# First cross attention: a quarter of its mask applied by GpSimd; maxima rows issued by SyncE; output copies moved in ScalarE's order; earlier gathers in the second cross; rotary weights prepared without TensorE

**Profiler page.** How to read it: one execution, slowest core, us unless ns; L and a number is a source line. 1 busy time by engine, 2 the same in 40 slices (tenths; PEclk the granted TensorE clock), 3 DMA queues, 4 the chain that set the end, 5 groups by cost and what they waited for, 6 DMA issues and landing times. The chain is left out here.

```text
span 1649.1 us, 44211 instructions
## 1 busy us (share of the span) xinstructions
PE 1381.9 (84%) x15744; PEld 1100.1 (67%) x15744; DVE 1138.1 (69%) x4095; ACT 798.6 (48%) x1969; POOL 743.5 (45%) x1085
## 2 busy tenths in 40 slices
PE   1688888847999997968999999999854787866998
PEld 0466666735666665946778777778643666656998
DVE  5567766478888754658887878877545666656777
ACT  1355554634555543415565556565432665543332
POOL 3776774145444311136666666666436444230000
PEclk9899999867999997979999999999975999967999
DMA  4423331036555410010000000000005444200000
GB/s 124 124 79 89 100 89 36 2 114 180 153 159 166 147 39 1 1 39 2 2 1 2 2 2 2 2 1 2 2 7 137 131 128 129 60 1 4 17 16 16
DMA packets 79768, 95.17 MB, mean 58 GB/s; under 512 B 11281, under 2 KB 70993, under 8 KB 74200
## 3 DMA queue, kind: packets, MB, share of 16 engines
q1 hardware_dynamic: 72488, 90.13, 18.9%
q10 hardware_dynamic: 7088, 2.51, 0.6%
HBM read 70.10 MB, written 21.00 MB: 55 GB/s over the span
## 5 line engine op out<-in xcount | busy, mean ns | idle before, releaser
L1233 POOL TENSOR_TENSOR rot_qk<-rot_turns 128x512 f32<-128x512 f32 x128 | 163.8, 1280 | 160.9 <-DVE rot_turns L1354 157.9
L602 ACT ACTIVATE cross_expT<-cross_scoreB 128x512 f32<-128x512 f32 x256 | 151.5, 600 | 131.6 <-PE cross_scoreB L792 117.9
L723 DVE CUSTOM_DVE_ANT_0 self_seen<-self_scoreA,v_causal 128x128 bf16<-128x128 f32 x512 | 113.5, 281 | 79.4 <-PE self_scoreA L792 79.4
L1271 ACT COPY rot_pT<-rot_turn 128x512 f32<-128x512 f32 x128 | 81.8, 639 | 161.5 <-PE rot_out L1432 156.3
L1224 POOL TENSOR_TENSOR rot_probs<-rot_probs,rot_inv 128x512 f32<-128x512 f32 x128 | 132.9, 1040 | 24.7 <-DVE rot_inv L1317 22.5
L1251 ACT ACTIVATE rot_probs<-rot_score,rot_negmax 128x128 f32<-128x128 f32 x512 | 142.1, 435 | 0.0
L723 DVE CUSTOM_DVE_ANT_0 cross_seen<-cross_scoreA,cross_mask_q 128x128 bf16<-128x128 f32 x512 | 117.4, 286 | 34.6 <-PE cross_scoreA L792 34.6
L716 DVE TENSOR_REDUCE cross_negmax<-cross_scoreA 128x4 f32<-128x512 f32 x128 | 87.5, 688 | 73.1 <-PE cross_scoreA L792 71.3
L1354 DVE TENSOR_TENSOR rot_turns<-rot_proj,v_rope_cos 128x512 f32<-128x512 f32 x128 | 87.8, 686 | 56.0 <-PE rot_proj L1007 55.9
L792 PE MATMUL cross_scoreA<-cross_ks,cross_qs 125*128 125x128 bf16 x1024 | 104.5, 228 | 21.3 <-DMA cross_ks<-mask_scratch 8.3
L505 POOL TENSOR_SCALAR_AFFINE_SELECT self_expT<-self_expT 128x512 f32<-128x512 f32 x128 | 80.4, 634 | 70.9 <-ACT self_expT L602 70.0
(11 more groups left out here) (306 smaller groups left out, 4007.5 us busy)
## 6 DMA issues: line engine op xcount, KB each, us to landing
stack_scratch<-cross_part SPq DMA_DIRECT2D x32, 384.0 KB, 2.6
cross_qs<-stack_scratch SPq DMA_DIRECT2D x64, 192.0 KB
cross_ks<-stack_scratch SPq DMA_DIRECT2D x64, 192.0 KB
stack_scratch<-self_part SPq DMA_DIRECT2D x16, 384.0 KB
self_qs<-stack_scratch SPq DMA_DIRECT2D x32, 192.0 KB
self_ks<-stack_scratch SPq DMA_DIRECT2D x32, 192.0 KB
v_w_up<-in_L_ffn_up_weights SPq DMA_DIRECT2D x9, 512.0 KB, 6.7
v_w_down<-in_L_ffn_down_weights SPq DMA_DIRECT2D x9, 512.0 KB, 7.5
```

The source lines that it names most:

```text
L602: act.activation(expT[:, j % 4, :], scoreB[j % 2][:], ACT.Exp).then_inc(exp_done, 1)
L723: dve.tensor_tensor_reduce(seen[:, (8 * k + u) % 3, i, :], scoreA[u % 2][:, i * S:(i + 1) * S], hidden, -1.0, 3e38, ALU.add, ALU.min, to[: ...
L1233: pool.tensor_tensor(qk[:, n % 2, u % 2, u // 2], turns[:, i % 2, 0], turns[:, i % 2, 1, ::-1, :], ALU.add).then_inc(rotated, 1)
L1271: act.copy(pT[:, un % 2, :], turnb[:]).then_inc(pT_ready, 1)
```

**Old kernel.**

| | us |
|---|---|
| time, median of 3 | 1643.57 |
| the profiled execution's own time | 1650.84 |
| its span | 1649.1 |
| TensorE busy (PE), share | 1381.9, 84% |
| VectorE (DVE) | 1138.1, 69% |
| ScalarE (ACT) | 798.6, 48% |
| GpSimd (POOL) | 743.5, 45% |

**Computes.**

```python
x = x + L0_attn(ln(x))            # causal, 16 heads of 8; values of width 512, gelu, projection
x = x + L0_xattn(ln(x), ctx, mask[B,1,S,S])   # first cross: logits + a full mask, softmax, wo
x = x + L0_ffn(ln(x))             # expansion, butterfly stages, gelu, butterfly, contraction
x = x + L1_attn(ln(x))            # rotary, 16 heads of 64, causal
x = x + L1_xattn(ln(x), ctx, mask[B,1,1,S])   # second cross: logits + one mask row per batch
x = x + L1_ffn(ln(x))             # shared silu expert and 2 of 8 routed gelu experts
# each narrow attention:
logits = einsum('bhqd,bhkd->bhqk', q, k) * 8**-0.5 + mask      # (no scale in self attention)
out = softmax(logits) @ v
```

**Patch.** Six things change together.

- First cross, units j = 0 and 4 of each pair (the first of each batch): no mask product. ScalarE copies the scores to `plain`, GpSimd adds the mask to the copy a unit later, and ScalarE exponentiates the copy behind the exponential of unit j + 2. The raw masks have four buffers instead of two and are loaded a step later.
- The rows of maxima are sent by SyncE instead of ScalarE, in all three attentions: those of the second batch between the gather of queries and that of keys (in the second cross ahead of both gathers), those of the first batch at the end of SyncE's step.
- Second cross: SyncE gathers pair t - 1 in the step in which it writes it, where it was pair t - 2.
- ScalarE's copies of the output bank (and two of the first cross's turned output) come before the exponential of their unit instead of after it.
- The rotary weights: their last row comes spread over 127 partitions by DMA and is subtracted by GpSimd, a whole matrix per step over three steps, where TensorE did half a matrix per step over six.
- Five weight buffers of the first cross share the space of weights that are no longer used.

```diff
-            mraw = sb("mraw", [P, 2, 2, S])
+            mraw = sb("mraw", [P, 4, 2, S])
+            plain = sb("plain", [P, 2, G * S])
...
+        apart = lambda j: masked and j % 4 == 0
...
+            def max_rows(n, b):
+                sp.wait_ge(front_emptied, filled(f"max{b}", n))
+                sp.dma_start(qs[MAXROW:MAXROW + 3, n % LANES, :, b * S:(b + 1) * S], mT[:, n % 2, b, :]).then_inc(
+                    m_rows[b][n % 2], 16)
+
+            def write_parts(n):
+                sp.wait_ge(part3, n + 1)
+                if has(n - 2):
+                    sp.wait_ge(stacked[(n - 2) % LANES], STACKED * ((n - 2) // LANES + 1))
+                sp.dma_start(scratch[n % 2].rearrange("s c d h t -> (d h) (s c) t"),
+                             part[:, n % 2].rearrange("p s c t -> p (s c) t")).then_inc(scr_written[n % 2], 16)
+
+            def lane_free(n):
+                if n < LANES:
+                    set_rows(n)
+                sp.wait_ge(scr_written[n % 2], 16 * (n // 2 + 1))
+                if has(n - LANES):
+                    sp.wait_ge(b_ready, 8 * (n - LANES + 1))
+
             for t in range(STEPS):
-                n = t - 2
-                if has(n):
-                    r = n % LANES
-                    if n < LANES:
-                        set_rows(n)
-                    sp.wait_ge(scr_written[n % 2], 16 * (n // 2 + 1))
-                    if has(n - LANES):
-                        sp.wait_ge(b_ready, 8 * (n - LANES + 1))
-                    stack_queries(n, r)
-                    stack_keys(n, r)
-                n = t - 1
-                if has(n):
-                    sp.wait_ge(part3, n + 1)
-                    if has(n - 2):
-                        sp.wait_ge(stacked[(n - 2) % LANES], STACKED * ((n - 2) // LANES + 1))
-                    sp.dma_start(scratch[n % 2].rearrange("s c d h t -> (d h) (s c) t"),
-                                 part[:, n % 2].rearrange("p s c t -> p (s c) t")).then_inc(scr_written[n % 2], 16)
+
+                if kind == "cross1":
+                    if has(t - 1):
+                        write_parts(t - 1)
+                else:
+                    if has(t - 2):
+                        lane_free(t - 2)
+                        stack_queries(t - 2, (t - 2) % LANES)
+                    if has(t - 4):
+                        max_rows(t - 4, 1)
+                    if has(t - 2):
+                        stack_keys(t - 2, (t - 2) % LANES)
+                    if has(t - 1):
+                        write_parts(t - 1)
                 if cross and t and has(t + 1):
                     if has(t - 3):
                         sp.wait_ge(front_filled, filled("v0", t - 3))
                     load_ctx(t + 1)
+                if kind == "cross1":
+                    if has(t - 4):
+                        max_rows(t - 4, 1)
+                    if has(t - 1):
+                        lane_free(t - 1)
+                        stack_queries(t - 1, (t - 1) % LANES)
+                        stack_keys(t - 1, (t - 1) % LANES)
+                n = t - 2
+                if masked and has(n):
+                    if has(n - 4):
+                        sp.wait_ge(added, 2 * (n - 3))
+                    sp.dma_start(mraw[:, n % 4], a["mask_k"][:, 2 * n:2 * n + 2, :]).then_inc(mask_loaded[n % 4], 16)
                 n = t - 1
                 if masked and has(n):
-                    if has(n - 2):
-                        sp.wait_ge(mask_split, n - 1)
-                    sp.dma_start(mraw[:, n % 2], a["mask_k"][:, 2 * n:2 * n + 2, :]).then_inc(mask_loaded[n % 2], 16)
                     if has(n - LANES):
                         sp.wait_ge(max_done, MAXES * (n - LANES + 1))
                     sp.dma_start(mask_q[:, n % LANES], a["mask_q"][:, 2 * n:2 * n + 2, :]).then_inc(
                         mask_q_loaded[n % LANES], 16)
+                if has(t - 3):
+                    max_rows(t - 3, 0)
...
                         for i, name in enumerate(LATE):
-                            sp.dma_start(whole_weights(v, i), a[name]).then_inc(late_loaded[i], 16)
+
+                            sp.dma_start(whole_weights(v, i)[0:P - 1], a[name][0:P - 1]).then_inc(late_loaded[i], 16)
+                            sp.dma_start(whole_weights(v, i)[P - 1:P], a["L1_attn_b" + name[1]]).then_inc(late_loaded[i], 16)
                             for half in range(2):
-                                sp.dma_start(bias_half(v, i, half), a["L1_attn_b" + name[1]][:, half * 512:(half + 1) * 512]
-                                             ).then_inc(late_loaded[i], 16)
+                                sp.dma_start(last_spread(v, i, half), a[name][P - 1:P, half * 512:(half + 1) * 512].to_broadcast(
+                                    [P - 1, 512])).then_inc(late_loaded[i], 16)
...
+            def add_mask(n, j):
+                pool.wait_ge(exp_done, 8 * n + j + 1)
+                scores = plain[:, j // 4, :].rearrange("p (h q) -> p h q", h=G)
+                hidden = mraw[:, n % 4, j // 4, :].unsqueeze(1).to_broadcast([P, G, S])
+                pool.tensor_tensor(scores, scores, hidden, ALU.add).then_inc(added, 1)
...
+                    if masked and j % 4 == 1 and has(e):
+                        add_mask(e, j - 1)
...
+                    if u in (1, 3) and masked and late_matrix(t) is not None:
+                        i, half = late_matrix(t), (u - 1) // 2
+                        pool.wait_ge(late_loaded[i], 16 * 4)
+                        pool.tensor_tensor(half_of(i, half)[0:P - 1], half_of(i, half)[0:P - 1], last_spread(v, i, half),
+                                           ALU.subtract).then_inc(less_done, 1)
...
-                act.wait_ge(front_emptied, filled(f"max{b}", n))
-                act.dma_start(qs[MAXROW:MAXROW + 3, n % LANES, :, b * S:(b + 1) * S], mT[:, n % 2, b, :]).then_inc(
-                    m_rows[b][n % 2], 16)
...
+                    if u == 0 and masked and has(t - 6):
+                        copy_onT(t - 6, 1)
+                    if u == 3 and has(t - 5):
+                        copy_out(t - 5, 1)
                     if u == 5 and masked and has(t - 5):
                         copy_onT(t - 5, 0)
+                    if u == 7 and has(t - 4):
+                        copy_out(t - 4, 0)
                     if has(e):
                         i = 8 * e + j
                         act.wait_ge(b_ready, i + 1)
-                        if i >= 4:
-                            act.wait_ge(pv_done, i - 3)
-                        act.activation(expT[:, j % 4, :], scoreB[j % 2][:], ACT.Exp).then_inc(exp_done, 1)
-                    if u == 0 and masked and has(t - 6):
-                        copy_onT(t - 6, 1)
+                        if apart(j):
+                            if i >= 8:
+                                act.wait_ge(late_exp, i // 4 - 1)
+                            act.copy(plain[:, j // 4, :], scoreB[j % 2][:]).then_inc(exp_done, 1)
+                        else:
+                            if i >= 4:
+                                act.wait_ge(pv_done, i - 3)
+                            act.activation(expT[:, j % 4, :], scoreB[j % 2][:], ACT.Exp).then_inc(exp_done, 1)
+                        if masked and j % 4 == 2:
+                            act.wait_ge(added, i // 4 + 1)
+                            if i >= 6:
+                                act.wait_ge(pv_done, i - 5)
+                            act.activation(expT[:, j % 4 - 2, :], plain[:, j // 4, :], ACT.Exp).then_inc(late_exp, 1)
                     if u == 0 and has(t - 3):
                         copy_values(t - 3, 0)
...
-                    if u == 3 and has(t - 5):
-                        copy_out(t - 5, 1)
...
-                    if u == 5 and masked and late_part(t):
-                        name, half = late_part(t)
-                        act.wait_ge(less_done, t - NP)
-                        act.activation(of_part(name, 0, half), lateb[:], ACT.Copy, scale=late_scale[name]).then_inc(highs, 1)
+                    if u in (4, 6) and masked and late_matrix(t) is not None:
+                        i, half = late_matrix(t), (u - 4) // 2
+                        act.wait_ge(less_done, 2 * i + half + 1)
+                        act.activation(of_part(LATE[i], 0, half), half_of(i, half), ACT.Copy, scale=late_scale[LATE[i]]).then_inc(highs, 1)
...
-                    if u == 7 and has(t - 4):
-                        copy_out(t - 4, 0)
...
-                    if u == 7 and masked and late_part(t):
-                        name, half = late_part(t)
-                        dve.wait_ge(highs, t - NP + 1)
-                        dve.scalar_tensor_tensor(of_part(name, 1, half), lateb[:], late_scale[name],
-                                                 of_part(name, 0, half).bitcast(F32), ALU.mult, ALU.subtract).then_inc(lows, 1)
+                    if u in (5, 7) and masked and late_matrix(t) is not None:
```

(63 more changed lines are left out.)

**Effect.** Slower: a run takes 7.3% more time than it did.

The kernel after takes 1761.49 us (median of four, 1760.33 to 1765.43) against 1643.26 us before (median of four): 1.0726 times as long, 95% interval 1.0706 to 1.0745. The profiled execution took 1761.06 us, its span is 1758.5 us.

What follows compares the result with a forecast made beforehand. It took TensorE as the limit in the steady first cross (38.85 of 40 us), and TensorE's wait for ScalarE's output copy elsewhere. Gains summed to 50 us, less some for SyncE losses: 1600 us, range 1580 to 1627.

Steps and rivals of the forecast that it cites:

- the sum: Whole kernel: the gains forecast for the three attentions, the start and the rotary matrices, 50 us before losses at SyncE.
- a gain of 2 us: End of the first cross: rotary matrices take three steps instead of six, counted at 2 us.
- SyncE's queue in order holds things back: SyncE's queue: its order holds back gathers and mask loads; part of the 1665 us case; slower by over 0.2% got 0.07.
- the other side: SyncE's queue and GpSimd's additions cost 1.5 us per step over 48 steps, giving 1665 us; slower by over 0.2%: 0.07.
- 15 us of gain forecast: First cross: 23 us of mask products leave TensorE, part turns into waits for VectorE or the late exponential; 15 us counted.
- far from full: First cross: ScalarE and GpSimd gain 1.2 and 2.3 us of work per step and still stay far from full.
- 23 us forecast: Second cross: shorter TensorE waits for the output copy and the maxima rows, after other dependencies take some back, 23 us.
- issued ahead of the large gathers: Second cross: maxima rows go ahead of the gathers, cutting the 5.0 us in 120 us that TensorE's weight loads waited.
- The 4 us from earlier gathers at the start: Start of the second cross: first scores waited 8.3 us for gathers that now begin a step earlier; 4 us gained.
- Two thirds of both waits: Second cross: of the waits for output copy and maxima rows, other dependencies take back about a third; 23 us counted.
- 6 us forecast: Self attention: the output copy wait, about 19 us over 32 copies, goes, of which a third comes back; 6 us.

**Why the prediction was wrong.**

It said 1600 us (1580 to 1627) and faster with a chance of 0.90. Measured: 1761.49 us, 7.3% slower. The main cause is that the new loads of the rotary weights, in transfers of 127 partitions, kept one DMA engine of sixteen busy and the rest of the core waiting: with the same bytes cut otherwise, some 110 of the 118 us were gone. Even so the forecast would have missed: with the loads recut the kernel took 1651.8 us, 1.0028 of before (1.0010 to 1.0047), where the sum had a gain of 43 us.

- **The main cause was not in the sum.** The step that failed was to count the new preparation of the rotary weights, three steps instead of six, at a gain of 2 us and not to price its transfers. The change loads each matrix in 127 rows and spreads the last row over 127 partitions. In those loads the DMA share was 0.06, one engine of sixteen, and 26 GB/s: 3.1 MB took some 120 us, and in 94 us of that, in two stretches, no compute engine ran an instruction. With the matrix rows cut into 112 and 15 and the last row spread over 128 partitions (the recut loads), the kernel took 1651.8 us instead of 1761.5, at a share of 0.70. In the kernel before, loading the same matrices as 127 and 1 rows alone added 50.1 us (one run). The Trainium skill, "DMA: Bandwidth & Descriptors", section "Why a DMA increments its semaphore by 16 and not by 1", gives the rule: the transfer is split over the largest count up to 16 that divides the slowest dimension of both sides, so that 127 partitions use one engine. The trace agrees: 0.06 is one sixteenth. The count of 127 stood in the diff.
- **"SyncE's queue in order holds things back" was named as the other side, and with GpSimd's additions sized at 1.5 us per step, 1665 us in all.** The steps show a part of that: the first cross went from 14.97 to 16.26 us per step and the second from 11.70 to 12.35, while self attention got shorter. It has no term for the standstill. There the queue passed the delay on, and TensorE waited 80.4 us for a 12 KB row, but it did not make it: with the rows back on ScalarE's queue and the slow loads kept, the kernel took 1751.5 us (one run), as the last gathers, the mask and GpSimd's first subtraction waited for the same loads.
- **First cross: 15 us of gain forecast, 14.4 us of loss measured.** Two terms failed. The time freed on TensorE was put at 1.4 us per step, four mask products of 0.36 us, 23 us in all; it was 0.90 us (busy 14.34 us of each step before, 13.44 after), so 14 us at most. The 0.36 us was the busy time of the products' own records over their count; a record lasts 0.44 us, so the records overlap. And the forecast let a third of the freed time go to waits, where waits took all of it and more: TensorE was busy 33.87 us of 40 instead of 38.85, in steps that had grown. With the loads recut, the masks back on TensorE gave 10.1 us, and the rows back on ScalarE's queue 11.6 us, of which 0.6 us per step lay in the first cross; both gave 23.5 us and a step of 14.71 us instead of 16.23. By the waits, GpSimd's way costs by delaying the split of the maxima (TensorE waited 7.3 us for it in 160 us, with the masks on TensorE only its weight loads did, 0.2) and ScalarE's copy of the turned output (9.7 us, then 4.4). SyncE stood before the rows of maxima for 75.6 of 160 us, which delays the loads issued behind them: ScalarE waited 12.0 us for raw masks and VectorE 7.2 us for stage weights; with the rows on ScalarE's queue 0.5 us and none. That GpSimd and ScalarE stayed far from full was true (21.7 and 23.0 us busy of 40) and no argument: what counts is when a result comes.
- **Second cross: 23 us forecast, 8.0 us lost.** The mechanism of the copy was right: TensorE's wait of 18.9 us in 120 vanished, and single steps ran at 10.6 us. The step that failed was that the rows of maxima would also come sooner, "issued ahead of the large gathers". In the diff that holds of the second batch's rows alone; the first batch's are issued at the end of SyncE's step, behind the gathers. TensorE's wait for rows grew from 3.4 us in 120 to 17.8, once per step. With the loads recut and the rows on ScalarE's queue it fell from 15.6 to 9.7 us and the step from 11.99 to 11.36 us. A part of the wait for the copy then came back (10.2 us), as ScalarE stops for its own issue. What keeps the wait for rows at 9.7 us, the earlier gathers for one, was not separated. The 4 us from earlier gathers at the start did not come: the first scores waited 8.1 us for them after 8.3. (Two thirds of both waits would be 25 us and not the 23 of the sum.)
- **Self attention: 6 us forecast; right in kind and too small.** The step fell from 15.1 to 14.65 us, and the first cross began 13.9 us sooner, 8.5 us of it by the last pair's cast in self attention. The wait for the output copy fell from 12.8 to 1.0 us in 160 us. That the copies put first are the cause is argued from that wait; no run puts them back alone.

What was worth having is among the copies put first, the earlier gathers, the later mask loads in four buffers and TensorE freed of the rotary matrices: with those, recut loads, and masks and rows as before, the kernel takes 1628.3 us where the kernel before, timed beside it, took 1648.3: 1.3% less. Which of them gives how much was not separated.

**What to carry to other kernels.**

Look at the outermost count of every new transfer before pricing anything else: while transfers of 127 rows were under way the DMA engines moved 26 GB/s, and with the rows cut into 112 and 15 and the spread row on 128 partitions 189, gathers beside them included. Here a few bytes that TensorE waits for did not belong in the queue that carries the large gathers, even if that spared ScalarE the issue: moving them back gave 11.6 us. An engine at half load is no free place in a chain with fixed order: ask at which unit its result is due, and what stands behind it. And price an instruction that is taken away by what the engine's busy time per step falls, not by its own records: four products of 0.36 us freed 0.90 us.

**What the runs showed of the hardware beyond that.**

- While 127-row transfers were outstanding, eight of the next eleven DMA issues from SyncE took 8.4 to 14.7 us each instead of 0.2 to 0.9: the issuing engine itself stood still. The recut loads were all issued in 7 us. The same was seen with the matrices alone loaded as 127 rows and 1 (single issues of 18.7 and 19.0 us).
- With the rows of maxima issued by ScalarE, a second queue of the profile (q10) carries 7088 packets and 2.51 MB; issued by SyncE, 2192 packets and 1.33 MB, and the rest goes through SyncE's. The Trainium skill, "DMA: Bandwidth & Descriptors", section "Queues, rings and completion order", says that each of the two issuing engines has a row of rings of its own, one on each of the same 16 DMA engines; the two queues of the profile agree. The 11.6 us between the two places hold SyncE's stops as well as the queue and do not show by themselves what a separate ring is worth.
- GpSimd's subtraction of 128x256 elements, the split of the mask, took 1.49 us on the mean in the first cross after the change (400 to 560 us), 0.88 us with the loads recut and the masks on TensorE, 1.48 us with the rows on ScalarE's queue instead, and 0.73 us with both. So the length goes with GpSimd's way. In the kernel after, all ten of these subtractions (1.18 to 1.66 us) ran while VectorE worked on a butterfly product or sum with two SBUF inputs that had begun 0.6 us earlier; at 449.75 us such a product took 1.63 us, and the subtraction that began at 450.35 took 1.63 us too. With both put back none of the eleven began behind such an instruction, and all took 0.72 to 0.74 us; the products took 1.09 to 1.13 us on the mean instead of 1.10 to 1.49. The Trainium skill, "GPSIMD Engine Reference", section "Specifications", says that GpSimd shares its SBUF interfaces with VectorE and contends with instructions of two SBUF inputs; these records agree, though no run changes the overlap alone.
